# Score masks as two 64-row products in each head's half of the array, and key and value loads on another engine's DMA queue

**Trace summary.** One profiled execution on the slowest core, in us unless ns is written; L12 is line 12 of the kernel. 1 busy time (PEld: TensorE's weight loads), 2 busy tenths in 40 slices (PEclk: granted clock), 3 DMA queues, 4 the chain that ended last, 5 costly groups with the idle time before them and its releaser, 6 DMA issues.

```text
span 5538.7 us, 79808 instructions
## 1 busy us (share of the span) xinstructions
PE 5007.7 (90%) x30464; PEld 2580.5 (47%) x30464; DVE 4084.2 (74%) x9211; ACT 2867.9 (52%) x3317; POOL 226.1 (4%) x257
## 2 busy tenths in 40 slices
PE   5488989877499999999999999999999999899999
PEld 4333434466444333333333343333443333488888
DVE  7454655477578888888998788898888987455555
ACT  3233534422135667656676656666666777423222
POOL 1000000023200000000000000000000000200000
PEclk8676877877668999999999999999999999799999
DMA  4633030045630020030020020020120000201010
GB/s 150 161 70 63 24 60 21 25 156 184 188 62 15 9 48 14 18 53 10 9 43 12 22 51 13 5 47 12 25 48 9 9 9 9 65 22 39 20 39 8
DMA packets 233790, 255.29 MB, mean 46 GB/s; under 512 B 68336, under 2 KB 172016, under 8 KB 231088
## 3 DMA queue, kind: packets, MB, share of 16 engines
q1 hardware_dynamic: 233408, 250.19, 18.9%
HBM read 143.63 MB, written 104.92 MB: 45 GB/s over the span
## 4 chain that ended last, share of the span: by engine, by line
PE 71%; DVE 18%; issue 4%; SPq 3%; DMA 2%; ACT 2%; POOL 0%; DVEq 0%; ACTq 0%; POOLq 0%
PE psum L783 22%; PE psum L713 18%; PE psum L76 13%; DVE maxes_dense L863 11%; PE psum L742 5%; PE psum L679 4%; PE psum L702 2%; SPq L615 2%; PE psum L709 1%; PE psum L751 1%; PE psum L723 1%; PE psum L1528 1%; SPq L599 1%; DMA keys_sparse<-parts_scratch 1%; PE psum L761 1%
## 5 line engine op out<-in xcount | busy, mean ns | idle before, releaser
L820 ACT ACTIVATE probs_dense<-psum 128x1024 f32<-128x1024 f32 (+3 forms) x2304 | 2078.5, 951 | 1057.6 <-PE psum L742 754.3
L863 DVE TENSOR_REDUCE maxes_dense<-psum 128x1 f32<-128x512 f32 x3584 | 2233.8, 684 | 250.3 <-PE psum L713 238.8
L713 PE MATMUL psum<-keys_dense,queries_dense 48*128 48x512 f32 (+3 forms) x4608 | 1492.5, 478 | 137.5 <-DMA queries_dense<-parts_scratch 54.4
L713 PEld LDWEIGHTS psum<-keys_dense,queries_dense 48*128 48x128 f32 x4608 | 639.9, 190 | 1478.5 <-DVE maxes_dense L863 1097.0
L783 PE MATMUL psum<-probs_dense,values_dense 128*32 128x512 f32 (+3 forms) x9216 | 1180.8, 591 | 0.0
L742 PE MATMUL psum<-queries_dense,keys_dense 50*128 50x512 f32 (+3 forms) x4608 | 835.1, 411 | 10.0 <-ACT probs_dense L820 9.8
L856 DVE CUSTOM_DVE_ANT_0 masked_scores_dense<-psum,causal_add 128x128 f32<-128x128 f32 (+3 forms) x1024 | 454.3, 488 | 183.5 <-PE psum L713 164.0
L742 PEld LDWEIGHTS psum<-queries_dense,keys_dense 50*128 50x128 f32 x4608 | 451.6, 192 | 132.5 <-ACT probs_dense L820 60.6
L856 DVE CUSTOM_DVE_ANT_0 masked_scores_sparse<-psum,after_add 128x512 f32<-128x512 f32 x512 | 326.7, 687 | 238.9 <-PE psum L702 237.3
L820 ACT ACTIVATE probs_sparse<-psum 128x1024 f32<-128x1024 f32 x224 | 223.0, 1023 | 286.0 <-PE psum L679 123.4
L1635 ACT ACTIVATE activated<-psum 128x512 f32<-128x512 f32 x208 | 124.5, 598 | 417.4 <-PE psum L76 408.2
(11 more groups left out here) (292 smaller groups left out, 5388.3 us busy)
## 6 DMA issues: line engine op xcount, KB each, us to landing
v_scratch<-ve_s SPq DMA_DIRECT2D x96, 256.0 KB, 2.7
parts_scratch<-part_high SPq DMA_DIRECT2D x24, 1024.0 KB, 4.2
parts_scratch<-part_low SPq DMA_DIRECT2D x24, 1024.0 KB, 6.8
queries_dense<-parts_scratch SPq DMA_DIRECT2D x384, 64.0 KB
keys_dense<-parts_scratch SPq DMA_DIRECT2D x42, 512.0 KB, 17.1
keys_sparse<-parts_scratch SPq DMA_DIRECT2D x24, 512.0 KB, 18.7
queries_sparse<-parts_scratch SPq DMA_DIRECT2D x192, 64.0 KB
ao_scratch<-aos_dense SPq DMA_DIRECT2D x64, 128.0 KB, 2.0
```

Source lines behind the costliest of these rows:

```text
L713: m = pe.matmul(bank[:, 0:width], q[rows(h, TROWS), h // 2, b * P:(b + 1) * P], k[rows(h, TROWS), h // 2, kc * STRIP:kc * STRIP + width], ...
L820: act.activation(probs[i % 6][:, :, first_col:STRIP], psum[:, at2:at2 + 2, first_col:STRIP], ACT.Exp, scale=SCALE, **extra).then_inc(exp_d ...
L863: m = dve.tensor_reduce(mx[:, h * BLOCKS + b, kc:kc + 1], bank, AX.X, ALU.max)
```

**Timings so far.**

| quantity | value |
|---|---|
| time, median of 3 runs | 5556.12 us (5492.98 to 5577.65) |
| the profiled execution's own time | 5541.0 us |
| span of the profiled execution | 5538.7 us |
| PE busy | 5007.7 us (90%) |
| DVE busy | 4084.2 us (74%) |
| ACT busy | 2867.9 us (52%) |
| POOL busy | 226.1 us (4%) |
| mean granted clock of TensorE | 0.898 |
| L679 mask products, dense | 1024 products, 148.1 us |
| L679 mask products, sparse | 384 products: 128 each for `tri_q`, `mask_k` and `tri_k`, 512 columns each |
| L863 DVE maximum, dense | 3584 reductions, mean 684 ns |
| sparse attention, 330 to 1110 us | PE busy 689.85, DVE 415.34, clock 0.79 |
| dense attention, 1535 to 4200 us | PE busy 2592.04, DVE 2320.33, ACT 1714.16, clock 0.95 |

**Reference program.**

```python
# the sparse attention
k_str = k.reshape(B, H, ns, 8, d)[..., -1, :]
fk = concat([broadcast(k_str), k_local_block])
fmask = concat([mstr, mloc])              # 0 where the key is not after the query, else -10000
w = softmax(einsum('bhnqd,bhnkd->bhnqk', fq, fk) * scale + fmask)
o = einsum('bhnqk,bhnkd->bhnqd', w, fv)
# the two dense ones
scores = einsum('bhqd,bhkd->bhqk', Q, K) / sqrt(16)
scores = where(causal, scores, -inf)
o = softmax(scores) @ V
```

**Modification.**

1. `add_masks` makes two products for each bank instead of one: `part` 0 and 1 are mask rows 0 to 63 and 64 to 127, each a product of 64 rows that lies in the half of the array of that head's parity. The order is part 0 even, part 0 odd, part 1 even, part 1 odd. The identity and the mask are stored as `[128, 2, 128]`, once in each half.
2. The loads of keys and values move from SP's order to POOL's queue: the dense stage's rest of the first keys, all values, and later groups' keys. SP keeps the first keys that are needed. In POOL's program, the load of group 1 stands ahead of the splitting of weights, and those of groups 2 and up after it.

```diff
-                def add_masks(banks, eye, mask, start, stop):
-
-                    for bank in banks:
-                        m = pe.matmul(bank, eye[:], mask[:], start=start, stop=stop)
+                def add_masks(banks, mask, start, stop):
+
+
+                    for part in range(2):
+                        for odd, bank in banks:
+                            own = slice(odd * HALF, (odd + 1) * HALF)
+                            addend = mask[own, part, :]
+                            if bank.shape[1] > addend.shape[1]:
+                                addend = addend.unsqueeze(1).broadcast_to([HALF, BLOCKS, P])
+                            m = pe.matmul(bank, eye2[own, part, :], addend, start=start and part == 0, stop=stop and part == 1)
                     return m
...
-                            add_masks([bank], ident_h, tri0_q, True, False)
+                            add_masks([(h, bank)], tri0_q2, True, False)
...
-                                m = add_masks([full[:, first_col:first_col + P] for full in pair], ident_bf, tri_key, False, True)
+                                m = add_masks([(odd, full[:, first_col:first_col + P]) for odd, full in enumerate(pair)], tri_key2, False, True)
...
-                                m = add_masks(pair, ident_h, mask_k[:, before:before + STRIP], False, True)
+                                m = add_masks(list(enumerate(pair)), mask_k2[:, :, before:before + STRIP], False, True)
                         else:
-                            add_masks(pair, ident_h, tri0_k, True, False)
+                            add_masks(list(enumerate(pair)), tri0_k2, True, False)
...
+                for tile, name in halves:
+                    for odd in range(2):
+                        sp.dma_start(tile[odd * HALF:(odd + 1) * HALF, :, :], d[name][:, 0:tile.shape[2]].rearrange("(a r) n -> r a n", r=HALF)).then_inc(masks_in, 16)
...
-                    load_keys(0, slice(STRIP, TOKENS), keys_in[0])
-                load_values(0)
...
-                    elif kind == "keys":
-                        if n >= 2:
-                            sp.wait_ge(weighed, ends[STRIPS * (n - 1) - 1])
-                        load_keys(n, slice(0, TOKENS), keys_in[n % 2])
-                        load_values(n)
...
+                def load(group):
+                    if group == 1:
+                        pool.wait_ge(weighed, ends[0])
+                    else:
+                        pool.wait_ge(weighed, ends[STRIPS * (group - 1) - 1])
+                    load_keys(pool, group, slice(0, TOKENS), keys_in[group % 2])
+                    load_values(pool, group)
+
+                if not sparse:
+                    load_keys(pool, 0, slice(STRIP, TOKENS), keys_in[0])
+                load_values(pool, 0)
+                load(1)
                 for i, (src, high, low) in enumerate(chunks):
...
+                for group in range(2, len(groups)):
+                    load(group)
```

More of the change, by code:

```diff
@@ L101, in _build @@
     ident = sbuf(ctx, "ident", [P, P])
-    ident_bf = sbuf(ctx, "ident_bf", [P, P], BF16)
-    ident_h = sbuf(ctx, "ident_h", [P, P], F16)
-    tri_key = sbuf(ctx, "tri_key", [P, P], BF16)
     tri_query = sbuf(ctx, "tri_query", [P, P], BF16)
@@ L182, in embed_sp @@
         def embed_sp():
-            for tile, name in ((ident, "c_ident"), (ident_bf, "c_ident_bf"), (ident_h, "c_ident_h"),
-                               (tri_key, "c_tri_key"), (tri_query, "c_tri_query")):
+            for tile, name in ((ident, "c_ident"), (tri_query, "c_tri_query")):
                 sp.dma_start(tile[:], d[name]).then_inc(consts_in, 16)
@@ L226, in turn @@
                 m.then_inc(turned, 1)
-            pe.wait_ge(consts_in, 5 * 16)
+            pe.wait_ge(consts_in, 2 * 16)
             turn(0)
@@ L542, in attend @@
             order.append(("weigh", n, (m, c)))
[L543 to L546, removed]
         order.append(("out", len(units) - 1, None))
@@ L578, in attend @@
                 causal_add = sbuf(st, "causal_add", [P, STRIP], BF16)
+                eye2 = sbuf(st, "eye2_bf", [P, 2, P], BF16)
+                tri_key2 = sbuf(st, "tri_key2", [P, 2, P], BF16)
+                halves = [(eye2, "c_ident_bf"), (tri_key2, "c_tri_key")]
             if sparse:
@@ L583, in attend, with load_keys, load_values @@
                 mask_q = sbuf(st, "mask_q", [P, P // STRIDE], F16)
-                mask_k = sbuf(st, "mask_k", [P, 2 * P * STRIDE - STRIP], F16)
+                eye2 = sbuf(st, "eye2_h", [P, 2, P], F16)
+                mask_k2 = sbuf(st, "mask_k2", [P, 2, 2 * P * STRIDE - STRIP], F16)
                 after_bias = sbuf(st, "after_bias", [P, 1])
-                tri0_q = sbuf(st, "tri0_q", [P, STRIP], F16)
-                tri0_k = sbuf(st, "tri0_k", [P, STRIP], F16)
-                masks = [(mask_q, "c_mask_q"), (mask_k, "c_mask_k"), (tri0_q, "c_tri0_q"), (tri0_k, "c_tri0_k")]
+                tri0_q2 = sbuf(st, "tri0_q2", [P, 2, P], F16)
+                tri0_k2 = sbuf(st, "tri0_k2", [P, 2, P], F16)
+                masks = [(mask_q, "c_mask_q")]
+                halves = [(eye2, "c_ident_h"), (mask_k2, "c_mask_k"), (tri0_q2, "c_tri0_q"), (tri0_k2, "c_tri0_k")]
+            mask_loads = len(masks) + 2 * len(halves) + 4
+            def load_keys(queue, group, tokens, loaded):
+                a, g = groups[group]
+                for odd in range(2):
+                    for i, (_, part) in enumerate(TERMS):
+                        src = parts_d[a][part][DIM + g * GROUP * HEAD_DIM:DIM + (g + 1) * GROUP * HEAD_DIM, tokens]
+                        first_row = odd * HALF + i * HEAD_DIM
+                        queue.dma_start(keys[group % 2][first_row:first_row + HEAD_DIM, :, tokens].bitcast(F32),
+                                        src.rearrange("(h o e) t -> o e h t", o=2, e=HEAD_DIM)[odd]).then_inc(loaded, 16)
+            def load_values(queue, group):
+                a, g = groups[group]
+                queue.dma_start(values[group % 2][:], v_d[a][g].rearrange("(b p) n -> p b n", p=P)).then_inc(values_in[group % 2], 16)
+                if sparse:
+                    queue.dma_start(str_values[group % 2][:], v_d[a][g].rearrange("(c p e) n -> p c e n", p=P, e=STRIDE)
+                                    [:, :, STRIDE - 1, :]).then_inc(str_in[group % 2], 16)
             def attend_sp():
@@ L600, in load_queries @@
                                          src.rearrange("(h o e) t -> o e h t", o=2, e=HEAD_DIM)[odd]).then_inc(queries_in[n % 8], 16)
[L602 to L616, removed]
                 def load_split(i):
@@ L631, in attend_sp @@
                 if sparse:
-                    load_keys(0, slice(0, TOKENS), first_keys_in)
+                    load_keys(sp, 0, slice(0, TOKENS), first_keys_in)
                     load_queries(0)
                 else:
-                    load_keys(0, slice(0, STRIP), first_keys_in)
+                    load_keys(sp, 0, slice(0, STRIP), first_keys_in)
                     load_queries(0)
-                    load_keys(0, slice(STRIP, TOKENS), keys_in[0])
-                load_values(0)
                 for kind, n, what in order:
@@ L674, in rows @@
                     return slice(h % 2 * HALF, h % 2 * HALF + n)
-                def add_masks(banks, eye, mask, start, stop):
-                    for bank in banks:
-                        m = pe.matmul(bank, eye[:], mask[:], start=start, stop=stop)
+                def add_masks(banks, mask, start, stop):
[6 more added lines that the diff above has]
+                            m = pe.matmul(bank, eye2[own, part, :], addend, start=start and part == 0, stop=stop and part == 1)
                     return m
-                pe.wait_ge(masks_in, 16 * (len(masks) + 4))
+                pe.wait_ge(masks_in, 16 * mask_loads)
                 for kind, n, what in order:
@@ L734, in attend_pe @@
                             continue
-                        turns = (0, 1)
                         pair = [psum[:, at2, :], psum[:, at2 + 1, :]]
@@ L739, in attend_pe @@
                             first_col = max(0, c - BLOCKS * j) * P
-                            for odd in turns:
+                            for odd in range(2):
                                 own, full = rows(odd, SROWS), pair[odd]
@@ L792, in compact @@
                         act.wait_ge(first_keys_in, 96)
-                        act.wait_ge(masks_in, 16 * (len(masks) + 4))
+                        act.wait_ge(masks_in, 16 * mask_loads)
                     else:
@@ L831, in attend_dve @@
                     chain.then(dve.memset(after_add[:, NSTR:], NEG0))
-                    dve.wait_ge(masks_in, 16 * (len(masks) + 4))
+                    dve.wait_ge(masks_in, 16 * mask_loads)
                     chain.then(dve.tensor_copy(after_add[:, NSTR - P // STRIDE:NSTR], mask_q[:]))
```

**Predicted.** TensorE and VectorE take turns in the dense stage, and TensorE sets the pace in the sparse stage. Gains of 35 + 25 - 5 + 45 + 10 = 110 us give 5445 us, range 5380 to 5520 us.

**Outcome.** Faster: a run takes 3.0% less time than it did.

The changed kernel took 5356.89 us (median of 4 runs, 5337.91 to 5369.02), beside 5539.63 us for the kernel before (4 runs, 5492.98 to 5577.65). The ratio is 0.9695 with a 95% interval of 0.9639 to 0.9752.

The account below looks back on a forecast made before the run.

Parts of the forecast that it names:

- The lone masks of the sparse attention: Sparse stage: the 128 lone `tri_q` products become two in one half, which costs back about 5 us.
- The paired masks of the sparse attention: Sparse stage: 128 pairs of full width, taken at 0.2 us saved each, 25 us.
- The dense masks: Dense diagonal: halves side by side save 0.1 to 0.2 us for each of 512 pairs, 35 us after VectorE's floor.
- The queues: Loads on POOL's queue: about 45 us gained from unblocked queries in the sparse stage, 10 us at the dense start.

**Why the prediction was wrong.**

The main cause of the gain: in the sparse attention, full-height mask products no longer stand between products of half height. The two halves of the array then run different tiles side by side, and TensorE's granted clock is at 1.2 GHz for 191 us of the stage instead of 377. With the new masks and the old queues the kernel took 5356.34 us, as the whole change did (5356.89). With 128 full-height products of only 16 columns added, one ahead of each tile's halved mask, the sparse attention went from 703 to 837 us, where it had been before (835).

The prediction was 5445 us, 110 us of gain. The median of before fell from 5556.12 to 5539.63 us with a fourth run, which makes 16 of the 88 us between forecast and result; the gain measured is 183 us.

- **The lone masks of the sparse attention.** These are 128 masks, each for one tile in one half of the array. The prediction said that two serial products in one half cost 5 us more than one of full height. This step failed by its sign: with them alone put back to full height the kernel took 5461.44 us, 104 us more. It counted the columns in one half and left out the work of the neighbouring tile, which lies in the other half and can now run meanwhile. Four tiles take 2.86 us instead of 4.15. Where the overlap is taken away the step comes near: with the short full-height product ahead of each halved mask four tiles take 4.76 us, and without the 0.45 us of the short products that is 0.15 us more than the 4.16 of full-height masks, 5 us over 32 units, an estimate. The Trainium skill, page "TensorEngine Tiling (Array Packing)", section "Key Properties", says that a change of tiling mode drains the engine, while different tiles may load and multiply in parallel. The traces agree: after the change mask products of one tile start between key products of another, and a short full-height product costs 0.11 us to the next start and ends that overlap.
- **The clock.** No term of the sum held it, though the table of before had a clock of 0.79 for the sparse attention. The 1.29 us that a block of four tiles saves in each unit are 41 us at full clock, and the sparse attention gained 132. TensorE was busy at the low clock for 318 us before and 122 after; if the full clock halves such time, the difference is worth up to 98 us, an estimate. That the full-height products do not bring the clock down by themselves was shown by adding some: with the lone full-height product issued twice the low clock took 164 us instead of 336, and the stage 756 us instead of 793. That the clock fell less because the work is packed more tightly is the reading that is left, and no run shows it apart from the overlap. Here the Trainium skill, page "TensorE: Matmul & The Clock Gate", section "What's actually happening", says that activity releases the throttle. The doubled product agrees, 0.89 against 0.79; the short products, which are added work too but end the overlap, took the clock from 0.86 to 0.76.
- **The paired masks of the sparse attention**, of two heads at a time and one in each half of the array, predicted at 25 us, were not run apart. With the lone masks at full height and the rest of the change in place, the sparse attention took 793 us instead of 835. That is 42 us for the pairs and the queues together, and 27 us against the 820 us of the run with the queues alone changed, so the term is roughly right or too small.
- **The dense masks.** The prediction took 0.1 to 0.2 us a pair for the two halves side by side, and gave half back to the pace of VectorE's maxima, which left 35 us. The mechanism was right: a score pair with its masks went from 0.55 to 0.38 us, 87 us over 512 pairs. With the masks alone changed the dense attention took 3213 us instead of 3273, 60 us, so that VectorE took back a third and the term was too small. The distance is clear of what single profiles differ by: the two with the masks of before have 3273 and 3278 us, the six with halved dense masks 3198 to 3218.
- **The queues.** The prediction put 45 us on queries that no longer stand behind a load that takes 29.26 us to issue, and 10 us on the dense start. This step failed: with nothing changed but the loads, on POOL's queue, the kernel took 5545.25 us, a ratio of 1.0011. The queries and their rows of the maximum were issued earlier, and TensorE went on no earlier: from the issue of a group's first key load to TensorE's next product it was 40.9 us before, 41.7 us there and 40.4 us in the changed kernel, while the group's 5 MB were under way. The waits stayed at 67.8 us there, and were 66.3 us in the changed kernel. The waits of the dense start, 35.2 and 19.2 us before, became one of 54.8 us. With 2.2 MB less to load at each of groups 2 and 3 their waits went from 19.8 us each to 11.9 and 15.3. The step took a queue that was blocked for the cause of a wait whose end is set by the bytes ahead of it.

The sum of what failed: 55 us too much for the queues; 109 us too little for the lone masks (5 of loss expected, 104 of gain), clock included; about 25 too little for the dense masks; 2 to 17 too little for the paired ones. That makes 81 to 96 us against a miss of 73 (183 less 110). The terms of the dense and the paired masks are from single profiles, so that the sum is not known more closely.

**What to carry to other kernels.**

Where products of half height alternate with a full-height one, however short, price the full one by what it ends, the work in the other half and the packing around it, and not by its columns. Where the granted clock of the stage is low, look at the clock as a term of the sum of its own: here 41 us of saved work at full clock came with 132 us of shorter stage. The busy share does not show this, as it was 0.90 before and 0.86 after. Before moving transfers to another queue, look at when the waiting transfer was issued and when the bulk ones landed; if the wait ends with the bulk, another queue does not shorten it. Fewer bytes did, though here without a gain in time that could be told (5361.47 us for 5356.89).

**What the runs showed of the hardware.**

TensorE can be busy almost without a gap in the records and still be granted the low clock. In the kernel before, from 840 to 880 us, it was busy for 39.65 of 40 us at a clock of 0.54, with no wait on DMA. The low clock began at 837.0 us, as a wait of 2.97 us on ACT began, and ended at 871.2; it began again at 874.6, after nearly 35 us with 0.35 us of gaps in all:

```profile
840.00:880.00 40.00, 39.65 (x176) 18.26 (x177) 16.96 (x49) 13.36 (x14) 0.00 (x0) 0.54 0.11 27
```

Adding 128 full-height products that change nothing in the output, 0.23 us each, to the kernel with full-height lone masks raised the clock of the sparse attention from 0.79 to 0.89 and did not lengthen the kernel (5461.44 to 5429.74 us). And 128 full-height products of 16 columns, added where the halves of the array ran side by side, cost 134 us (128 us by the ratios to the kernel before), though each takes 0.11 us to the next start.
